# Turning normalised Q with VectorE and DRAM in place of TensorE, in a gated cross-attention block

## The chip, the cores and the metric

One core of a Trainium2 chip runs the whole program once. The metric is device time in microseconds (us), the median of the runs. The engines have their own instruction queues and meet through semaphores: TensorE (PE, with its weight loads PEld), VectorE (DVE), ScalarE (ACT), GpSimd (POOL) and SyncE (SP), which here issues nearly all DMAs.

## The reference

A block in two halves on x (32 batches of 64 rows of 512) with a context of the same shape, all in float32:

```python
x = x + tanh(g_xattn) * xattn(layernorm(x), ctx)
x = x + tanh(g_ffn) * ffn(layernorm(x))
```

`xattn` makes Q (32 heads of 128) from the normalised rows, K and V (8 heads) from context and rows together (128 keys per batch), scales each row of Q and K to unit mean square times a weight, takes softmax over the keys and multiplies by V and by Wo. Four Q heads share a K/V head. `ffn` is a router over three experts (tanh, gelu, silu layers): from each row's normalised values and a ratio of mean absolute values it makes three logits, takes the two best experts of each batch by its first row, and adds their weighted outputs.

## The kernel before

**Tiling.** The 32 batches are handled in pairs (128 rows: two batches of 64), called cells; four cells are a quarter. The program loops over 4 quarters and, in each, over 4 pairs of K/V heads: 16 iterations `it`. An iteration has 8 units `s`: unit s works on cell s % 4 and on K/V head s // 4 of the pair. Units 0 to 3 also project K and V of their cell for both heads (`project_kv`), so they are long; units 4 to 7 are short. All projections are split products: each operand is held as a rounded part (`_hi`) and a rest (`_lo`), and three matmuls make one product (`split_product`, L1374 to L1376). Weights come from DRAM in pieces of 128x512 through a ring of four; ScalarE makes the high part (`high_piece`), GpSimd the low one (`low_piece`, L581).

**One unit of Q.** The order on TensorE in unit i is written out by hand in `iteration`: turn Q of unit i − 1 (`turn_q`, four 128x128 transposes, L1388, into the bank `ps_tq`), project Q of unit i (12 matmuls), in units 1 to 4 turn K of the cell before (`turn_k`, L1402), in long units project K and V (24 matmuls), project the attention output of unit i − 4 (`project_o`, 12 matmuls into `ps_y`), multiply V by the probabilities of unit i − 3 (`weigh_v`, into `ps_o`), and take the scores of unit i − 1 (`scores`, L1426, into `ps_s`). In between, ScalarE squares Q (`q_part`), VectorE adds the epsilon (`sum_q`, L875), GpSimd takes the power (L576), VectorE scales (`scale_q`, L880), TensorE turns, and ScalarE copies the turned Q out of `ps_tq` (`q_turned`, L676).

**One unit of P.** VectorE takes the row maxima of the scores (`row_max`, L912), ScalarE the exponentials (`softmax`, L692), VectorE divides (`normalise`, L917 and L919) and turns the result in blocks of 32x32 (`turn_p`, L925) into `p_blocks`. SP stores that to DRAM (`put_p`, L433) and loads it back in four DMAs that put the blocks in order (`get_p`, L441) into `pT`; ScalarE and VectorE make its two parts (`p_high`, L667, and `p_low`, L885) for `weigh_v`. `o_high` and `o_low` (L671, L889) do the same for the output, and `add_y` (L931) adds its projection to y.

**VectorE's order in a unit** is, before: row_max(i − 2), normalise and turn_p(i − 2), router parts, k_turned, sum_q(i), p_low(i − 3), scale_q(i), turned input rows, K and V parts, add_y(i − 4), scale_k, o_low(i − 3). SP's order in a unit is: put_p, one weight piece, get_p, the other pieces.

**Other work in the loop.** In quarters 0 to 2, units 2 and 3 also turn a normalised row tile and a context tile of the next quarter (`turn_rows`, L1381, also into `ps_tq`). In iterations 4 to 13 the router's statistics of cells that are finished are made in the loop: mean and variance (`gate_stats`), normalising (`gate_apply`, L946), three dot products with the router's columns (`gate_dot`, L954) and the sum of absolute values (`gate_strength` on ScalarE). In quarters 1 and 2 there is one cell per iteration: its statistics are taken in unit 3, and the rest follows in units 4 to 7 ("short"). In iterations 12 and 13 there are two, one in units 0 to 3 ("long") and one as before. The last two iterations run the router's decisions, and behind the loop come the experts for 18 tiles of two batches, whose rows are loaded by `load_tile`.

Of the kernel before, what the change touches and what calls it, by code (L numbers as in the profile page):

```python
# [5 lines left out]
B, S, D = 32, 64, 512  # L6
HEADS, KVH, HD = 32, 8, 128
# [35 lines left out]
def flamingo_block(nc, x, ctx_rows, g_xattn, g_ffn, wq, wk, wv, wo, qnw, knw, gate_w, gate_b, w1, b1, w2, b2, consts, x2_dram, p_dram, out):  # L43
# [15 lines left out]
    with es:  # L59
# [29 lines left out]
        qhat_all = part(GRP)  # L89
        qT = part(GRP).rearrange("p (b g s) -> p b g s", b=NB, g=GRP)  # L90

        pT = part(GRP)

# [3 lines left out]
        qhat = qhat_all.rearrange("p (g d) -> p g d", g=GRP)  # L97
# [31 lines left out]
        hx = [khat_all, qhat_all]  # L129
# [7 lines left out]
        hgt = sb("hgt", [P, NE])  # L137
        gate_stat = sb("gate_stat", [P, 1, 6]), sb("gate_mom", [P, 5, 1]), sb("gate_mean", [P, 1]), sb("gate_vare", [P, 1])
        gate_mean, gate_vare = gate_stat[2:]
        gate_rstd = sb("gate_rstd", [P, 1])  # L140
# [40 lines left out]
        by_tile_ = lambda t: t[:, :, :].rearrange("p b (h i c) -> p (b h) i c", h=2, i=4)  # L181
        pT_view = pT.rearrange("p (i r c) -> p r i c", i=4, r=GRP)
# [8 lines left out]
        def bank(name, n=1):  # L191
# [21 lines left out]
        q_done, kv_done, tq_done, tk_done, s_done, o_done, y_done = (sem(n) for n in (  # L213
            "q_done", "kv_done", "q_transposed", "k_transposed", "scores_done", "o_done", "y_done"))
        q_sq, q_eps, q_pow, q_set = (sem(n) for n in ("q_squared", "q_eps", "q_rsqrt", "qhat_set"))
        k_sq, k_eps, k_pow, k_set = (sem(n) for n in ("k_squared", "k_eps", "k_rsqrt", "khat_set"))
        vhi_set, vlo_set, qT_set, kT_set = (sem(n) for n in ("v_hi_set", "v_lo_set", "qT_set", "kT_set"))
# [4 lines left out]
        g_stats, g_mom, g_eps, g_pow, g_norm, g_dot, g_abs, g_kept, gw_in, gw_in2, f_bias, b1_in, b2_in, s_rows = (sem(n) for n in (  # L222
            "gate_stats", "gate_moments", "gate_eps", "gate_rstd", "gate_xn_set", "gate_dots", "gate_strength", "gate_kept",
# [128 lines left out]
        def gated(it, q):  # L352


            if q in (1, 2):
                return (("short", it - ITS, it - q * ITS),)
            if q == QUARTERS - 1 and not isinstance(it, int):
                return tuple((("long", "short")[j], it * 2 - (2 * GATED - 2 * CELLS) + j, it * 2 - 2 * GATED + j) for j in range(2))
            return ()
# [1310 lines left out]
```

## Time and profile before

| | |
|---|---|
| median of 3 runs | 1675.22 us (1673.75 to 1675.86) |
| the profiled execution | 1674.22 us |
| its span, first to last instruction | 1672.3 us |
| busy: TensorE, VectorE, ScalarE, GpSimd | 97%, 64%, 57%, 41% |
| mean granted TensorE clock | 0.994 |
| moved by DMA | 187.12 MB, 36.0% of the DMA engines' span |

The shares are of the span of the profiled execution. Times in views of the trace count from its first instruction. A row of a timeline gives start, duration, engine, line, operation, what is written and read, and in brackets the idle time before it with what ended that.

### The profile page before, as it was taken

The numbers are of one execution on the slowest core, as the hardware profiler recorded it, in microseconds if no ns is written. First come the engines' busy times: TensorE is split into PE (matmuls) and PEld (weight loads), VectorE is DVE, ScalarE is ACT, GpSimd is POOL, SyncE is SP. The second block draws the span as 40 slices with busy tenths as digits, with TensorE's granted clock in tenths as the row PEclk, the third lists the DMA queues.
The fourth block names the chain that finished last, engine by engine and source line by source line (L and its number), as shares of the span: only waits on it lengthen the run. The fifth ranks groups of instructions, "written<-read, shape, count | busy, mean of one in ns | idle before, by whom it ended". The sixth has DMA issues, their size and how long they took to land.

```text
span 1672.3 us, 29636 instructions
## 1 busy us (share of the span) xinstructions
PE 1615.2 (97%) x8396; PEld 1353.0 (81%) x8396; DVE 1076.1 (64%) x2203; ACT 946.7 (57%) x3543; POOL 685.0 (41%) x604
## 2 busy tenths in 40 slices
PE   6999999999999999999999999999999998899998
PEld 5778888888887878787888888888888887788886
DVE  5666666665656575656666666666666686797764
ACT  4655656565646565656555565656564756555443
POOL 4443535353636353544444453545463544400000
PEclk9999999999999999999999999999999999999999
DMA  4443434242524243434433333434252434411111
GB/s 140 145 146 104 136 95 138 87 146 85 166 88 150 88 130 91 137 114 133 132 114 105 114 112 101 125 112 147 84 166 83 156 98 133 164 45 45 43 45 29
DMA packets 167987, 187.12 MB, mean 112 GB/s; under 512 B 20704, under 2 KB 102880, under 8 KB 167904
## 3 DMA queue, kind: packets, MB, share of 16 engines
q1 hardware_dynamic: 166896, 185.53, 36.0%
q8 instruction: 38, 0.62, 0.1%
q10 hardware_dynamic: 1008, 0.59, 0.1%
q14 instruction: 45, 0.37, 0.1%
HBM read 143.52 MB, written 42.53 MB: 111 GB/s over the span
## 4 chain that ended last, share of the span: by engine, by line
issue 44%; POOL 25%; PE 19%; DVE 6%; ACT 2%; SPq 1%; DMA 1%; POOLq 1%; DVEq 0%; ACTq 0%
POOL w_lo L581 18%; POOL ssk L576 3%; POOL ssq L576 2%; PE ps_kv L1374 2%; PE ps_kv L1376 2%; PE ps_kv L1375 2%; PE ps_o L1374 1%; PE ps_q L1376 1%; PE ps_q L1374 1%; PE ps_o L1376 1%; PE ps_q L1375 1%; PE ps_o L1375 1%; ACT ps_tp L692 1%; PE ps_s L1374 1%; PE ps_s L1376 1%
## 5 line engine op out<-in xcount | busy, mean ns | idle before, releaser
L576 POOL TENSOR_TENSOR ssq<-ssq,half 128x4 f32<-128x4 f32 x128 | 167.3, 1307 | 597.7 <-DVE ssq L875 597.7
L581 POOL TENSOR_TENSOR w_lo<-raw,w_hi 128x512 fp32r<-128x512 f32 x316 | 402.2, 1296 | 2.5 <-ACT w_hi L650 2.5
L692 ACT ACTIVATE ps_tp<-ps_s,nmax 128x128 f32<-128x128 f32 x512 | 173.6, 339 | 224.8 <-DVE nmax L912 224.8
L1374 PE MATMUL ps_kv<-w_hi,kvt_hi 128*128 128x512 f32 x640 | 258.9, 404 | 2.3 <-DVE work L894 2.2
L1376 PE MATMUL ps_kv<-w_hi,kvt_lo 128*128 128x512 f32 x640 | 251.6, 393 | 0.0
L1375 PE MATMUL ps_kv<-w_lo,kvt_hi 128*128 128x512 f32 x640 | 250.2, 391 | 0.0
L1374 PE MATMUL ps_y<-w_hi,parts 128*128 128x512 f32 x512 | 205.4, 401 | 0.0
L1375 PE MATMUL ps_y<-w_lo,parts 128*128 128x512 f32 x512 | 203.5, 397 | 0.0
L1376 PE MATMUL ps_y<-w_hi,parts 128*128 128x512 f32 x512 | 201.4, 393 | 0.0
L650 ACT ACTIVATE w_hi<-raw 128x512 fp32r<-128x512 f32 x316 | 182.6, 664 | 0.6 <-DMA raw<-in_L_ffn_w 0.6
L683 ACT ACTIVATE work<-ps_kv 128x128 f32<-128x128 f32 x256 | 67.1, 276 | 186.6 <-PE ps_kv L1376 186.6
L671 ACT ACTIVATE parts<-ps_o 128x512 fp32r<-128x512 f32 x128 | 76.4, 597 | 159.2 <-PE ps_o L1376 158.2
L1374 PE MATMUL ps_q<-w_hi,kvt_hi 128*128 128x512 f32 x384 | 159.9, 416 | 2.4 <-DVE kvt_lo L863 2.4
L1376 PE MATMUL ps_q<-w_hi,kvt_lo 128*128 128x512 f32 x384 | 151.6, 395 | 0.0
L1375 PE MATMUL ps_q<-w_lo,kvt_hi 128*128 128x512 f32 x384 | 150.3, 391 | 0.0
L1374 PEld LDWEIGHTS ps_kv<-w_hi,kvt_hi 128*128 128x128 f32 x640 | 120.8, 189 | 27.3 <-DVE work L894 4.9
L1376 PEld LDWEIGHTS ps_kv<-w_hi,kvt_lo 128*128 128x128 f32 x640 | 120.5, 188 | 26.7
L1375 PEld LDWEIGHTS ps_kv<-w_lo,kvt_hi 128*128 128x128 f32 x640 | 121.1, 189 | 23.0
L917 DVE RECIPROCAL rinv<-rsum 128x4 f32<-128x4 f32 x128 | 22.7, 178 | 176.6 <-ACT ps_tp L692 176.5
L1426 PE MATMUL ps_s<-work 128*128 128x128 f32 x1024 | 135.7, 276 | 0.0
L1426 PEld LDWEIGHTS ps_s<-work 128*128 128x128 f32 x1024 | 126.0, 192 | 0.1
L880 DVE TENSOR_TENSOR work<-ps_q,ssq 128x512 f32<-128x512 f32 x96 | 66.4, 692 | 75.3 <-POOL ssq L576 74.5
(334 smaller groups left out, 3657.9 us busy)
## 6 DMA issues: line engine op xcount, KB each, us to landing
raw<-in_L_xattn_Wq SPq DMA_DIRECT2D x128, 256.0 KB, 3.0
raw<-in_L_xattn_Wo SPq DMA_DIRECT2D x128, 256.0 KB, 2.7
p_scratch<-work SPq DMA_DIRECT2D x128, 256.0 KB, 2.0
work<-p_scratch SPq DMA_DIRECT2D x512, 64.0 KB, 1.9
raw<-in_L_xattn_Wk SPq DMA_DIRECT2D x30, 256.0 KB, 2.9
raw<-in_L_xattn_Wv SPq DMA_DIRECT2D x30, 256.0 KB, 2.8
raw<-in_L_ffn_w SPq DMA_DIRECT2D x24, 256.0 KB, 2.8
x_scratch<-y SPq DMA_DIRECT2D x4, 1024.0 KB, 5.5
```

The source lines that it names most:

```text
L576: pow_ = lambda out, a, n: nc.gpsimd.tensor_tensor(out, a, half[:, 0:n], ALU.pow)
L581: nc.gpsimd.tensor_tensor(piece_home(w_lo, it, j), raw_piece(it, j), as_fp32(piece_home(w_hi, it, j)), ALU.subtract).then_inc(w_lo_set, 1)
L650: nc.scalar.activation(piece_home(w_hi, it, j), raw_piece(it, j), ACT.Copy).then_inc(w_hi_set, 1)
L671: nc.scalar.activation(oT_hi[:, :, :, :], ps_o[:, :].rearrange("p (b g s) -> p g b s", b=NB, g=GRP), ACT.Copy).then_inc(oThi_set, 1)
L683: last = nc.scalar.activation(khat[:, b, hh, :], kv_all[:, 0, b, hh, :], ACT.Square, accum_out=ssk[:, 0, b * 2 + hh:b * 2 + hh + 1])
L692: last = nc.scalar.activation(prob[:, r, :], ps_s[:, r * HD:(r + 1) * HD], ACT.Exp, bias=nmax[:, r:r + 1], accum_out=rsum[:, r:r + 1])
L880: V.tensor_tensor(qhat[:, :, :], q_bank[s].rearrange("p (g d) -> p g d", g=GRP), ssq[:, 2, :].unsqueeze(2).to_broadcast([P, GRP, HD]), ALU ...
L917: V.reciprocal(rinv[:, :], rsum[:, :]).then_inc(inv_set, 1)
L1374: mm(out, a_hi_, b_hi_, start=k == 0, stop=False)
L1375: mm(out, a_hi_, b_lo_, start=False, stop=False)
L1376: last = mm(out, a_lo_, b_hi_, start=False, stop=k == n - 1)
L1426: last = mm(ps_s[:, r * HD:(r + 1) * HD], qT[:, b, g:g + 2, :].rearrange("p g s -> p (g s)"), kT[:, c, b, hh, :], start=True, stop=True)
```

## The change

Q is no longer turned by TensorE. VectorE scales Q in place in its PSUM bank and turns it there in 32x32 blocks into `q_blocks`; ScalarE's queue stores that to DRAM, and SP loads it back in four DMAs at the head of the next unit. TensorE's scores wait for that load, and its projections for the turn that frees a bank. The copy `q_turned` goes. `add_y` and `o_low` move to behind `row_max` of the next unit (add_y(i − 5), o_low(i − 4)). The router's dot products are taken on the raw rows in units 1 to 3, through a copy in `ps_tq`; mean and scale are applied later, to the three sums (`router_logits`, with column sums from `gate_weights`). `gate_strength` reads the raw row and normalises as it goes, in unit 4 (and 5). The first row tiles of the experts are loaded in halves, one per unit, and the order of the last units is written anew on every engine.

```diff
+            def get_q(turned, half):
+                sp.wait_ge(q_out, turned * 16)
+                sp.wait_ge(s_done, turned)
+                for j in range(4):
+                    src = q_dram[half].rearrange("(i k) (j x) -> j k i x", i=4, j=4)
+                    sp.dma_start(qT[j * 32:(j + 1) * 32, :].rearrange("k (i x) -> k i x", i=4), src[j]).then_inc(q_in, 16)
             def unit_loads(it, s):
+                if since(it, s, 1):
+                    turned = it * UNITS + s if isinstance(it, int) else sp.snap(it * UNITS + s)
+                    get_q(turned, (s + 1) % 2)
...
-                if s == 5:
+                if s == CELLS:
                     sp.wait_ge(tab_set, 1)
                     sp.wait_ge(stat_out, 16)
-                    for t in range(3):
-                        load_tile(t)
+                if s >= CELLS:
+                    load_half((s - CELLS) // 2, s % 2)
+            get_q(N, 1)
+            put_p(N - 1, 0)
...
             def q_part(i, s):
                 act_e.wait_ge(q_done, i + 1)
-                wait(act_e, tq_done, i)
+                wait(act_e, q_out, 16 * i)
...
-            def q_turned(m):
-                act_e.wait_ge(tq_done, m + 1)
-                nc.scalar.activation(qT[:, :, :, :], ps_tq[:, :].rearrange("p (g b s) -> p b g s", g=GRP, b=NB),
-                                     ACT.Copy).then_inc(qT_set, 1)
+            def put_q(i, half):
+                act_e.wait_ge(q_turn, i + 1)
+                act_e.dma_start(q_dram[half], q_blocks).then_inc(q_out, 16)
...
-                    if since(it, s, 1):
-                        q_turned(i - 1)
                     q_part(i, s)
...
                     if since(it, s, 3):
                         o_high(i - 3)
+                    put_q(i, s % 2)
...
-                V.tensor_tensor(qhat[:, :, :], q_bank[s].rearrange("p (g d) -> p g d", g=GRP),
-                                ssq[:, 2, :].unsqueeze(2).to_broadcast([P, GRP, HD]), ALU.mult).then_inc(q_set, 1)
+                heads = q_bank[s].rearrange("p (g d) -> p g d", g=GRP)
+                V.tensor_tensor(heads, heads, ssq[:, 2, :].unsqueeze(2).to_broadcast([P, GRP, HD]), ALU.mult).then_inc(q_set, 1)
+            def turn_q(i, s):
+                dve.wait_ge(q_set, i + 1)
+                turn_blocks(q_bank[s], q_blocks).then_inc(q_turn, 1)
...
+            def gate_dot(q, k, j, e, row, cell):
+                if e == 0:
+                    dve.wait_ge(gw_in, 16)
+                    dve.wait_ge(y_added, cell + (q * (UNITS * ITS) - CELLS + 1))
+                    if not j:
+                        dve.wait_ge(g_kept, k + 1)
+                if e or j:
+                    dve.wait_ge(g_dot, k * NE + e)
+                V.tensor_scalar(ps_tq[:, :], row, 1.0, None, ALU.mult).then_inc(g_copy, 1)
+                dve.wait_ge(g_copy, k * NE + (e + 1))
+                V.tensor_tensor_reduce(out=ps_tq[:, :], in0=ps_tq[:, :], in1=gw_sb[:, :, e], scale=1.0, scalar=0.0,
+                                       op0=ALU.mult, op1=ALU.add, accum_out=hgt[:, j, e:e + 1]).then_inc(g_dot, 1)
...
+            one_cell = {1: ((0, 0), (0, None)), 2: ((0, 1),), 3: ((0, 2),)}
+            two_cells = {1: ((0, 0), (0, 1), (0, None)), 2: ((0, 2), (1, 0), (1, None)), 3: ((1, 1), (1, 2))}
...
                     if since(it, s, 2):
                         row_max(i - 2)
+                    if since(it, s, 5):
+                        if s < 5:
+                            add_y(i - 5, before + (s + 3) % CELLS)
+                        else:
+                            if s == 5:
+                                wait(dve, y_next, q * 16)
+                            add_y(i - 5, q % 2 * CELLS + s - 5)
+                    if since(it, s, 4):
+                        o_low(i - 4)
...
                     scale_q(i, s)
+                    turn_q(i, s)
...
+                    gate_parts(it, q, s)
...
-            def turn_q(m):
-                pe.wait_ge(q_set, m + 1)
-                wait(pe, qT_set, m)
-                for g in range(GRP):
-                    last = nc.tensor.transpose(ps_tq[:, g * P:(g + 1) * P], qhat[:, g, :], ident)
-                last.then_inc(tq_done, 1)
...
             def scores(m, s):
-                pe.wait_ge(qT_set, m + 1)
+                pe.wait_ge(q_in, 64 * (m + 1))
...
                 if s == prep_stage(it, q) + 2:
                     pe.wait_ge(xn_set, p + 1)
-                    pe.wait_ge(qT_set, i)
+                    pe.wait_ge(ctx_lo, p)
+                    if q:
+                        pe.wait_ge(g_dot, it * NE + (2 - ITS * NE))
                     turn_into(ps_tq, xn, lat_t)
                 if s == prep_stage(it, q) + 3:
                     pe.wait_ge(crow_in, it * 16 + 16)
-                    pe.wait_ge(qT_set, i)
+                    pe.wait_ge(lat_lo, p + 1)
+                    if q:
+                        pe.wait_ge(g_dot, it * NE + (3 - ITS * NE))
                     turn_into(ps_tq, xrow, ctx_t)
...
+                    elif 1 <= s <= CELLS:
+                        pe.wait_ge(q_turn, i)
+                    elif since(it, s, 2):
+                        pe.wait_ge(q_turn, i - 1)
                     project_q(i, s, par, first_chunk if start and s == 0 else None)
```

## Rows read from the trace of the kernel before

**Rows 1.** The page's busy line: engine, us, share, instructions.
```profile
PE 1615.2 (97%) x8396; PEld 1353.0 (81%) x8396; DVE 1076.1 (64%) x2203; ACT 946.7 (57%) x3543; POOL 685.0 (41%) x604
```
**Rows 2.** Windows, one unit each: length, engines' busy time, clock, DMA share, GB/s.
```profile
237.91:245.96 8.05, 8.05 (x48) 6.93 (x47) 5.37 (x11) 5.81 (x22) 1.81 (x2) 1.00 0.18 59
253.58:261.17 7.59, 7.59 (x45) 6.53 (x43) 5.04 (x10) 5.81 (x22) 4.76 (x5) 1.00 0.54 170
497.18:506.68 9.50, 8.32 (x48) 6.86 (x47) 6.79 (x19) 5.69 (x22) 1.94 (x3) 1.00 0.15 45
514.82:522.97 8.15, 7.85 (x45) 6.47 (x44) 5.51 (x11) 5.69 (x22) 5.13 (x5) 1.00 0.49 156
```
**Rows 3.** TensorE's timeline, two places behind scores.
```profile
708.08 1.05 PE L1426 MATMUL ps_s<-work 128*128 128x128 f32 x8
708.97 0.62 PE L1388 MATMUL ps_tq<-cst,work 128*128 128x128 f32 x4
709.34 0.47 PE L1374 MATMUL ps_q<-w_hi,kvt_hi 128*128 128x512 f32 x1
...
1424.61 1.05 PE L1426 MATMUL ps_s<-work 128*128 128x128 f32 x8
1425.41 0.48 PE L1374 MATMUL ps_q<-kvt_hi 128*128 x1
```
**Rows 4.** VectorE's timeline in a gated short unit.
```profile
782.09 0.68 DVE L912 TENSOR_REDUCE nmax<-ps_s 128x4 f32<-128x512 f32 x1
...
785.38 0.72 DVE L925 STREAM_TRANSPOSE work<-ps_tp 128x512 f32<-128x512 f32 x1
786.02 0.82 DVE L954 CUSTOM_DVE_ANT_0 work<-rows 128x512 f32<-128x512 f32 x1
...
788.43 0.69 DVE L880 TENSOR_TENSOR work<-ps_q,ssq 128x512 f32<-128x512 f32 x1 [0.90 <-POOL ssq L576]
789.04 0.68 DVE L931 TENSOR_TENSOR y<-ps_y,y 128x512 f32<-128x512 f32 x1
...
790.23 0.68 DVE L912 TENSOR_REDUCE nmax<-ps_s 128x4 f32<-128x512 f32 x1
```
**Rows 5.** VectorE's timeline in an ordinary short unit.
```profile
255.02 0.68 DVE L912 TENSOR_REDUCE nmax<-ps_s 128x4 f32<-128x512 f32 x1
...
259.03 0.17 DVE L875 TENSOR_SCALAR ssq<-ssq 128x4 f32<-128x4 f32 x1
...
260.32 0.69 DVE L880 TENSOR_TENSOR work<-ps_q,ssq 128x512 f32<-128x512 f32 x1
```
**Rows 6.** SP's timeline: P's store and its four loads.
```profile
251.44 0.35 SPq L433 DMA_DIRECT2D p_scratch<-work  x1
...
253.51 1.75 SPq L441 DMA_DIRECT2D work<-p_scratch  x4
```
**Rows 7.** The tile P goes through in DRAM: all its DMAs.
```profile
DMA to landing us min/median/max: 1.7/2.0/3.5
```
**Rows 8.** VectorE's timeline in unit 2 of a gated iteration.
```profile
470.70 0.68 DVE L912 TENSOR_REDUCE nmax<-ps_s 128x4 f32<-128x512 f32 x1
...
476.91 0.69 DVE L880 TENSOR_TENSOR work<-ps_q,ssq 128x512 f32<-128x512 f32 x1 [0.90 <-POOL ssq L576]
480.08 0.69 DVE L869 TENSOR_SCALAR kvt_hi<-ps_tq 128x512 f32 x1 [2.49 <-PE ps_tq L1381]
480.90 0.69 DVE L871 TENSOR_TENSOR kvt_lo<-ps_tq,kvt_hi 128x512 f32 x1
```
**Rows 9.** TensorE's timeline in the same unit.
```profile
469.26 0.38 PE L1426 MATMUL ps_s<-work 128*128 128x128 f32 x2
...
479.30 0.60 PE L1381 MATMUL ps_tq<-cst,rows 128*128 128x128 f32 x4
```
**Rows 10.** TensorE's timeline in the tail.
```profile
1415.09 0.58 PE L1374 MATMUL ps_o<-parts,v_hi 128*128 128x256 f32 x1 [3.71 <-DVE parts L885]
```
**Rows 11.** SP's timeline in the tail: the experts' first row tiles.
```profile
1400.58 7.19 SPq L473 DMA_DIRECT2D y<-x_scratch  x6
```

More of the change, by code:

```diff
@@ L721, in iteration @@
                         high_piece(it, j)
-                    for where, k, _cell in gated(it, q):
-                        if where == "long" and s == CELLS - 1 or where == "short" and s == UNITS - 1:
-                            gate_strength(k)
+                    for j, (k, cell) in enumerate(gated(it, q)):
+                        if s == strength_unit(j):
+                            at = act_e.snap(cell + (q - 1) % 2 * CELLS)
+                            gate_strength(it - ITS, k, j, y[:, bass.ds(at, 1), :].rearrange("p a d -> p (a d)"))
                     if s < CELLS:
@@ L1155, in iteration @@
                         turn_p(i - 2)
-                    for where, k, cell in gated(it, q):
-                        if where == "short" and s == CELLS:
-                            gate_apply(k, gate_row(q, cell))
-                        if where == "short" and s > CELLS:
-                            gate_dot(k, s - CELLS - 1, khat_all)
                     if 1 <= s <= CELLS:
@@ L1173, in iteration @@
                         rows_turned(p, prep_dst(kvt_hi, par, gp, 1), prep_dst(kvt_lo, par, gp, 1), 1)
-                    for where, k, cell in gated(it, q):
-                        if where == "long" and s == 1:
-                            gate_apply(k, gate_row(q, cell))
-                        if where == "long" and 1 <= s < CELLS:
-                            gate_dot(k, s - 1, xrow)
                     for step in chain_steps.get((it, s), ()) if isinstance(it, int) else ():
@@ L1198, in iteration @@
                             step(0)
-                    for where, k, cell in gated(it, q):
-                        if where == "long" and s == 0 or where == "short" and s == CELLS - 1:
-                            gate_stats(q, k, gate_row(q, cell), cell)
                     if start and s == 0:
@@ L1206, in iteration @@
                         first_low(3, 1)
-                    if since(it, s, 3):
-                        o_low(i - 3)
-                    if final and s == UNITS - 2:
+                    if final and s == UNITS - 1:
                         h_rows(0)
@@ L1513, in iteration @@
                             pe.wait_ge(w_lo_set, FIRST_LO if start else it * TURNS + 4 - FIRST_LO)
+                            if not start:
+                                pe.wait_ge(q_turn, i)
                         if start:
```

277 lines of the change are left out of this document (143 added, 134 removed).

## The prediction

> **What bounds the kernel now.** Read the page first. TensorE is busy 97% of the span [rows 1], so the question is where it still waits and what of its own work goes away. The second view is the table of windows, each cut from the start of one unit's score matmuls (L1426) to the start of the next one's. There are 128 units: in each head pair four long ones (units 0 to 3, with the K and V projections) and four short ones (4 to 7). An ordinary short unit takes 7.59 us and TensorE is busy for all of it; unit 4 takes 8.05 with the K turn in it [rows 2]. In the head pairs that also carry the router's work in short units (iterations 4 to 13, ten of them) the same units take 9.50 and 8.15, and TensorE's busy time is 1.2 and 0.3 us short of that. So TensorE bounds the ordinary units and something else bounds forty short ones.
>
> VectorE's timeline shows what. In a gated short unit the row maxima start at 782.09 and again at 790.23, 8.14 later, which is the unit [rows 4]. Between them VectorE turns P, does a router dot product (786.02, 0.82 us), scales Q late (788.43), adds y (789.04), and only then takes the next maxima, though the scores are long there. VectorE's round binds. In an ordinary unit the step behind P's turn (Q's sum of squares, L875) starts 4.01 us after the maxima, the scaling of Q 5.30 after [rows 5].
>
> **The four turns of Q leave TensorE.** With them, scores at 708.08 are followed by the projection at 709.34, 1.26 us. The trace has one place where scores are followed by a projection without turns, in the tail: 1424.61 to 1425.41, 0.80 us [rows 3]. A turn set so costs the bound engine 0.45 us, not the 0.62 of its busy time. The upper bound is that; the lower is the distance from turns to projection, 709.34 − 708.97 = 0.37. I take 0.45 since it is the same pair of operations. Of 128 turns the last lies in the tail, and I count the eight units of the first iteration half, because loads end part of them: 127 − 4 = 123, times 0.45 = **−55.4** (−45 to −57).
>
> **What VectorE takes over.** A block turn of 128x512 from PSUM is there already for P: 0.72 us, and the next instruction starts 0.82 after a producer that it must wait for [rows 4, 8]. Against that, adding y and the low half of the attention output (0.60 each [rows 4]) move from behind the scaling to behind the row maxima, where VectorE now idles for ScalarE's exponentials. New round of a short unit: scaling at 5.30 [rows 5], Q's turn at 6.12, end 6.76. TensorE's new short unit is 7.59 − 0.45 = 7.14. VectorE fits by 0.4. In units where Q's scaling comes late (6.34 after the maxima with the dot's 0.76 in it [rows 4], so 5.6 to 5.7 without) it is 7.1: a tie. ScalarE loses the copy of Q (L676) and gains one DMA issue, 0.35 us for a transfer of that size on SP [rows 6]; it stands behind the copy of the attention output and ahead of the exponentials, where ScalarE waits for the maxima anyway. In units 4 and 5 of the gated iterations the router's pass over |x| now lies ahead of it on ScalarE (it was in unit 7, and 3 for a second cell), which makes that store some 0.5 us late. TensorE's new waits for Q's turn (L1388 gone, its bank read by VectorE) are for the turn of one unit earlier in long units, over 5 us before its use, and two units earlier in short ones: 0.
>
> **Q's trip through DRAM.** The trace shows P's: store to first load 2.07 us, four loads issued in 1.75 [rows 6], a transfer lands 2.0 after its issue at the median, 3.5 at most [rows 7]. For Q: turn over at 6.84 after the maxima, store landed 8.8, last load issued 1.3 later, landed 12.1. Its scores are due two units after the earlier ones, 2 × 7.14 − 1.1 = 13.2 on the same clock (1.1: the maxima start that much after the scores do; see below). About 1 us to spare. The long units have 5 us more. SP's queue: Q's four loads 1.75, P's store 0.35, three weight loads of 0.4, the wait for the store 1.3, P's loads 1.75: 6.4 of 7.14. Queued behind Q's loads is P's store, and behind that the weights; Q's loads start some 1.9 after the maxima and end before P's turn is done at 4.0, so nothing behind them is later than now. The short unit moves half a MB more; its DMA share was 0.54 [rows 2], and p's part of that scaled to Q's gives some 0.8. I put down friction of 0.08 us in 64 short units, **+5**. Bounds: 0, and the whole gain of the short units, 64 × 0.45 = 29.
>
> On this the Trainium skill, page "DMA: Bandwidth & Descriptors", section "Latency and other measured facts", has a warning: memory latency is 0.2 us on average and 2 us at high load. The row's 2.0 us median shows no sign of load. By the page, an estimate, Q's two legs could each cost 1.8 us more; a short unit would grow by (3.6 − 1.0) / 2 = 1.3 and the sum would be 1686.
>
> **The router's products leave the short units.** Removed: (9.50 − 8.05) + 3 × (8.15 − 7.59) = 3.1 us per gated iteration [rows 2], ten times: **−31**. In the long units TensorE hides VectorE's new copies and products (about 1.7 us each), with one exception. The copies use the bank in which TensorE turns the next quarter's rows, and those turns now wait for the product of the same unit, in units 2 and 3 of iterations 4 to 11. In such a unit scores start at 469.26 and the row turns at 479.30, 10.04 later [rows 9]; without Q's turns 9.59. VectorE scales Q 6.21 after the maxima (470.70 to 476.91), the turn follows 0.82 later, the copy 0.64 after that (the spacing 785.38 to 786.02 behind P's turn), the product 0.82 after the copy (as 480.08 to 480.90 [rows 8]) and takes 0.9: over 9.4 after the maxima. The maxima start now 1.44 after the scores; with the additions moved behind them, about 1.1. So the row turns can go at 10.5: 0.9 to 1.25 late, I take 1.0. 16 times: **+16** (0 to +20). What is late next is the output projection, by the same.
>
> In iterations 12 and 13 two cells share one long part: two products per unit, 3.4 us, push VectorE some 1.5 us past the unit, and TensorE waits once per iteration: **+3** (0 to +6). The three extra router steps and the column sums lie in units of the second to last iteration where VectorE has room: 0.
>
> **The tail.** The six row loads block SP for 7.19 us at 1400.58 [rows 11]; P's store sits behind them and TensorE waits 3.71 at 1415.09 [rows 10]; its other gaps up to 1451, and the slower matmuls behind each of them, bring the tail's loss to an estimated 15 us. The change spreads the loads, 1.2 us per unit, but SP's new round (6.4 + 1.2) is then over 7.14, so Q's loads are late by some 0.5 to 1 us in the last units. Between a loss of 3 and the whole 15 I take **−5**.
>
> **Sum.** −55.4 − 31 + 16 + 3 + 5 − 5 = −67.4. The profiled execution took 1674.2 (span 1672.3, 1.9 around it); the runs' median is 1.0 higher, so 1675.2 − 67.4 = **1608**.
>
> **Rivals.**
> 1. Another round takes TensorE's place in the short units. For it: VectorE's tie at 7.1, SP's 6.4 of 7.14. Against: the same rounds have slack now. The short unit stays at 7.6: 1608 + 29 − 5 = 1632 (1620 to 1645).
> 2. More is gained: the products come in time and the tail closes. 1608 − 16 − 10 = 1582 (1578 to 1596). For it: only that VectorE's steps are added up here without overlap.
> 3. Slower, by Q's trip alone. It breaks even if a short unit grows by 73 / 64 = 1.1 us over mine; the trip spans two units, so it must be 2.3 plus the 1.0 spare, 3.3 us, longer than P's shows. Were every leg at P's worst, 3.5 [rows 7], it would be 3.0 longer and the unit 1.0: 1608 + 64 × 1.0 − 5 = 1667; with its 5.3 us of landings and issue doubled, the unit is 2.15 longer: 1608 + 138 − 5 = 1741. For it: half a MB more per short unit. Against: P's legs are at 2.0 in the median through the same stretches. The page's warning above is this case, at 1686; the trace does not bear it out so far.
> 4. The time stays: freed TensorE time is lost to waits of the same size everywhere. Against: TensorE has no gap at all in ordinary units.
>
> **Chances.** Mine (1596 to 1620) 0.57; first 0.21; second 0.13; third 0.06; fourth 0.03. Range 1582 to 1638. About 0.2% is what can be told from no change: faster 0.91, same 0.03, slower 0.06.
>
> **What would show it.** Ordinary short units at 7.1 to 7.2 with TensorE busy throughout; gated ones the same (unit 4 at 7.6); scores to projection 0.8; row turns of units 2 and 3 waiting about 1 us on VectorE's product in sixteen units; the wait of the weighted V on P near zero outside the tail; scores never waiting for Q's loads. The prediction fails if scores wait for Q's loads in most short units, or the maxima start right behind Q's turn with TensorE idle.

## The result, and the profile after

The changed kernel takes 1655.22 us (median of 4 runs, 1653.47 to 1658.34) against 1675.54: a ratio of 0.988, 95% interval 0.9865 to 0.9895. It is faster, by 20 us where 67 were forecast, and 17 us above the range.

The page first. The busy line of the changed kernel (engine, us, share, instructions) answers to [rows 1]:
```profile
PE 1569.7 (95%) x7884; PEld 1302.2 (79%) x7884; DVE 1188.7 (72%) x2355; ACT 895.3 (54%) x3415; POOL 671.5 (41%) x613
```
TensorE's work fell by 45.5 us, but its share fell from 97 to 95%: it waits more than before. Where, the windows show. These are cut at the starts of score matmuls as in [rows 2] (length, busy time of each engine, clock, DMA share, GB/s): units 4 and 6 of iteration 2, then units 4 to 7 of iteration 5.
```profile
237.44:245.04 7.60, 7.60 (x45) 6.52 (x44) 5.26 (x11) 5.33 (x21) 1.69 (x2) 1.00 0.41 123
253.46:261.13 7.67, 7.45 (x38) 6.09 (x38) 5.47 (x10) 4.92 (x21) 3.86 (x4) 1.00 0.70 225
495.11:502.70 7.59, 7.59 (x44) 6.51 (x43) 5.25 (x11) 5.77 (x22) 1.68 (x2) 1.00 0.41 123
502.70:511.21 8.51, 7.34 (x40) 5.99 (x38) 6.80 (x12) 6.26 (x24) 6.99 (x9) 1.00 0.84 250
511.21:519.08 7.87, 7.45 (x39) 6.10 (x39) 5.67 (x10) 5.17 (x21) 3.99 (x5) 1.00 0.69 214
519.08:526.85 7.77, 7.43 (x38) 6.09 (x38) 5.65 (x11) 5.34 (x22) 4.66 (x5) 1.00 0.77 234
```
Unit 4 is what was forecast: 7.59 or 7.60 us with TensorE full, in gated iterations too (9.50 before). Units 5 to 7 are not: TensorE idles 0.2 to 1.2 us in each, and the DMA share is 0.69 to 0.84 where it was 0.49 and 0.54. The list of waits says for what (engine, line, releaser; us in all, times, longest):
```profile
PEld ps_s L1475 <- DMA work<-q_scratch: 35.7, 37, 3.5
PEld ps_tq L1438 <- DVE hgt L993: 16.5, 16, 1.1
PE ps_s L1475 <- DMA work<-q_scratch: 27.6, 30, 3.3
PE ps_tq L1438 <- DVE hgt L993: 9.7, 16, 0.6
```
Scores wait for Q's loads, which the prediction had named as its failure: 35.7 us in the whole run (PEld), beside the 36.3 us by which units 5 to 7 of iterations 1 to 14 exceed the forecast of 7.14 each. The second pair is the forecast wait of the row turns. SyncE's timeline over one such unit answers to [rows 6] (start, us of issue):
```profile
506.38 1.75 SPq L457 DMA_DIRECT2D work<-q_scratch  x4
508.18 0.43 SPq L441 DMA_DIRECT2D p_scratch<-work  x1
508.79 0.41 SPq L404 DMA_DIRECT2D raw<-in_L_xattn_Wv  x1
511.75 1.76 SPq L449 DMA_DIRECT2D work<-p_scratch  x4
513.69 0.41 SPq L404 DMA_DIRECT2D raw<-in_L_xattn_Wv  x1
514.36 0.37 SPq L404 DMA_DIRECT2D raw<-in_L_xattn_Wo  x1
514.92 1.75 SPq L457 DMA_DIRECT2D work<-q_scratch  x4
```
From one set of Q's loads to the next SyncE goes round once: Q's loads, P's store, one weight, a wait until P's store has landed (511.75), P's loads, two weights. Here that takes 8.54 us, since P's store flies 3.5; on the means of iterations 4 to 11 the parts are 1.8 + 2.9 + 1.8 + 1.3 = 7.8 in unit 6, and 1.8 + 2.7 + 1.8 + 1.3 = 7.6 in unit 7, where the last part is one weight and the end of the loop. The prediction had 6.4. What passes through DRAM lands like this (over all DMAs of Q's tile, then of P's, as [rows 7]):
```profile
DMA to landing us min/median/max: 1.7/2.2/5.1
```
```profile
DMA to landing us min/median/max: 1.7/2.1/4.5
```
The medians moved little, as they hold the long units too. In the short units, where it counts, Q's store lands in 2.6 and its last load 2.4 to 3.4 us after its issue (means by unit), both forecast at 2.0.

In the gated unit 2, TensorE's timeline answers to [rows 9]:
```profile
466.42 1.05 PE L1475 MATMUL ps_s<-work 128*128 128x128 f32 x8
467.23 0.48 PE L1431 MATMUL ps_q<-w_hi,kvt_hi 128*128 128x512 f32 x1
...
476.77 0.66 PE L1438 MATMUL ps_tq<-cst,rows 128*128 128x128 f32 x4 [0.60 <-DVE hgt L993]
```
From scores to projection 0.81 (1.26 before; [rows 3]), to the row turns 10.35, where 10.5 was forecast.

The tail lost time. TensorE's timeline there answers to [rows 10], SyncE's to [rows 11], and VectorE's shows what the first gap waits for:
```profile
1391.75 0.76 PE L1431 MATMUL ps_y<-w_hi,parts 128*128 128x512 f32 x1 [4.45 <-DVE y L969]
...
1412.31 0.79 PE L1431 MATMUL ps_kv<-kvt_hi 128*128 x1 [5.85 <-DVE kvt_lo L1298]
```
```profile
1390.31 0.72 DVE L917 STREAM_TRANSPOSE work<-ps_tp 128x512 f32<-128x512 f32 x1
1390.95 0.65 DVE L969 TENSOR_TENSOR y<-ps_y,y 128x512 f32<-128x512 f32 x1
```
```profile
1397.43 1.06 SPq L577 DMA_DIRECT2D raw<-in_L_ffn_w  x2
1406.15 0.33 SPq L441 DMA_DIRECT2D p_scratch<-work  x1
1406.52 0.43 SPq L577 DMA_DIRECT2D raw<-in_L_ffn_w  x1
```
The output projection waits 4.45 us for an addition of y that now stands behind P's turn on VectorE. The second up projection waits for its fourth weight (the profile names VectorE's low half of a row tile; the one that this projection needs was done long before), which SyncE issues only at 1406.52: P's last store now stands ahead of it, and P is turned only at 1406. From the start of the last head pair to the end the execution takes 360.8 us, 346.3 before. Other kernels below with the same tail took 354 to 361, so the loss from there on is 8 to 14 us, the last head pair's own units included.

Means by unit over iterations 4 to 11, from score start to score start:

| unit | 0 | 1 | 2 | 3 | 4 | 5 | 6 | 7 |
|---|---|---|---|---|---|---|---|---|
| before | 13.06 | 13.55 | 13.98 | 13.94 | 9.50 | 8.14 | 8.15 | 8.15 |
| after | 12.69 | 13.07 | 14.36 | 14.34 | 7.59 | 8.66 | 7.80 | 7.53 |

### The profile page after: what moved, and what is told of

Read it like the earlier page. It is cut to its first block, busy times and chain, and to the rows that moved or that the text cites. A ratio compares the mean times of both kernels' runs of the same rounds, so it can differ in the third digit from the quotient of the medians.

```text
span 1653.6 us, 29259 instructions
## 1 busy us (share of the span) xinstructions
PE 1569.7 (95%) x7884; PEld 1302.2 (79%) x7884; DVE 1188.7 (72%) x2355; ACT 895.3 (54%) x3415; POOL 671.5 (41%) x613
## 4 chain that ended last, share of the span: by engine, by line
issue 43%; POOL 25%; PE 18%; DVE 7%; DMA 3%; ACT 2%; SPq 1%; POOLq 1%; DVEq 0%; ACTq 0%
POOL w_lo L606 17%; POOL ssq L601 4%; POOL ssk L601 3%; PE ps_kv L1431 2%; PE ps_kv L1432 2%; PE ps_kv L1433 2%; PE ps_q L1431 1%; PE ps_q L1433 1%; PE ps_q L1432 1%; PE ps_o L1431 1%; PE ps_o L1433 1%; PE ps_o L1432 1%; DVE work L917 1%; PE ps_s L1431 1%; PE ps_s L1433 1%
## 5 line engine op out<-in xcount | busy, mean ns | idle before, releaser
L601 POOL TENSOR_TENSOR ssq<-ssq,half 128x4 f32<-128x4 f32 x128 | 156.8, 1225 | 592.8 <-DVE ssq L908 592.8
L1475 PE MATMUL ps_s<-work 128*128 128x128 f32 x1024 | 140.9, 281 | 28.0 <-DMA work<-q_scratch 27.6
L952 DVE TENSOR_REDUCE nmax<-ps_s 128x4 f32<-128x512 f32 x128 | 88.0, 688 | 102.8 <-PE ps_s L1475 102.8
L1475 PEld LDWEIGHTS ps_s<-work 128*128 128x128 f32 x1024 | 126.1, 193 | 36.3 <-DMA work<-q_scratch 35.7
L689 ACT ACTIVATE work<-ps_q 128x128 f32<-128x128 f32 x384 | 101.3, 281 | 52.0 <-PE ps_q L1433 49.9
```

The source lines that it names most:

```text
L601: pow_ = lambda out, a, n: nc.gpsimd.tensor_tensor(out, a, half[:, 0:n], ALU.pow)
L689: last = nc.scalar.activation(q_blocks[:, g * HD:(g + 1) * HD], q_bank[s][:, g * HD:(g + 1) * HD], ACT.Square, accum_out=ssq[:, 0, g:g + 1])
L952: V.tensor_reduce(nmax[:, :], ps_s[:, :].rearrange("p (r k) -> p r k", r=GRP), AX.X, ALU.max, negate=True).then_inc(max_set, 1)
L1475: last = mm(ps_s[:, r * HD:(r + 1) * HD], qT[:, r * P:(r + 1) * P], kT[:, c, r // 2, hh, :], start=True, stop=True)
```

## The experiments

All numbers of this table are of the same kind: the time and the ratio to the kernel before, units 5, 6 and 7 together (means of iterations 4 to 11; three times the forecast 7.14 is 21.4), and for Q of units 4 to 6 of the same iterations the flight of its store, the wait from that landing to SyncE's first load, and the time from there to the last landing.

| kernel | us | ratio (95%) | units 5 to 7 | store | wait | loads |
|---|---|---|---|---|---|---|
| changed | 1655.2 | 0.988 (0.9865 to 0.9895) | 23.99 | 2.63 | 0.78 | 4.26 |
| quarter weights | 1622.1 | 0.968 (0.966 to 0.970) | 21.87 | 2.35 | 0.45 | 3.45 |
| half weights | 1641.7 | 0.980 (0.978 to 0.983) | 23.16 | 2.40 | 1.05 | 3.74 |
| row tile late | 1664.1 | 0.994 (0.992 to 0.995) | 23.12 | 2.56 | 0.65 | 3.96 |
| row tile early | 1643.1 | 0.981 (0.979 to 0.982) | 23.25 | 2.58 | 0.62 | 4.00 |
| one load of Q | 1641.9 | 0.980 (0.978 to 0.982) | 23.20 | 2.42 | 0.82 | 3.88 |
| the same from ScalarE | 1645.4 | 0.982 (0.980 to 0.983) | 24.07 | 2.33 | 1.29 | 3.72 |
| weights before P | 1735.1 | 1.038 (1.034 to 1.042) | 28.79 | 3.41 | 0.37 | 3.90 |
| P's store from ScalarE | 1674.5 | 0.999 (0.998 to 1.001) | 25.48 | 2.28 | 1.08 | 4.58 |
| one load each | 1646.1 | 0.983 (0.981 to 0.986) | 23.60 | 3.20 | 0.06 | 3.42 |
| one load each, half weights | 1617.3 | 0.965 (0.961 to 0.969) | 21.83 | 2.89 | 0.09 | 2.75 |
| three fixes | 1625.3 | 0.970 (0.968 to 0.971) | 23.05 | 2.65 | 0.55 | 3.90 |
| three fixes, one weight ahead of P | 1661.2 | 0.992 (0.990 to 0.993) | 25.33 | 3.94 | 0.18 | 3.72 |
| three fixes, two weights behind P's store | 1643.9 | 0.981 (0.980 to 0.983) | 24.41 | 3.72 | 0.02 | 3.50 |
| three fixes, P's store from ScalarE | 1651.5 | 0.986 (0.984 to 0.988) | 24.84 | 2.29 | 0.81 | 4.35 |

**A quarter of the weights.**
```diff
-                sp.dma_start(dst, src).then_inc(ld[j % RING], 16)
+                sp.dma_start(dst[0:P // 4], src[0:P // 4]).then_inc(ld[j % RING], 16)
```


> Each weight load inside the head pairs brings only the first 32 of 128 partitions (the other rows of the pieces keep old weights, so the projections are not the reference's). Number and order of SyncE's instructions stay. Theory (Q's loads wait in the DMA behind the weight pieces issued just ahead of them): Q's last load lands 2.0 to 2.3 us after its issue in units 4 to 7 instead of 2.4 to 3.3, the scores no longer wait for it, units 5 to 7 of iterations 1 to 14 fall from 7.5 to 9.0 us to 7.15 to 7.35, the 36 us over 7.14 shrink under 10, the time is near 1627. Rival A (SyncE's own round and the order of its issues is too long): the units stay within 0.2 us, 1655. Rival B (the 512-byte pieces of Q's own four loads are slow): landings stay over 2.4, time over 1648.

Measured 1622.1. Units 5 to 7 of iteration 5, windows as above:
```profile
491.90:499.19 7.29, 7.29 (x41) 5.99 (x39) 6.25 (x12) 5.56 (x23) 5.76 (x8) 1.00 0.68 200
499.19:506.47 7.28, 7.28 (x39) 6.13 (x39) 5.64 (x11) 5.32 (x21) 4.64 (x5) 1.00 0.55 174
506.47:513.66 7.19, 7.19 (x41) 6.03 (x39) 5.76 (x11) 5.32 (x21) 4.78 (x5) 1.00 0.58 170
```
TensorE is full again: with the bytes gone the units are 7.2 to 7.3, so neither VectorE's nor ScalarE's round holds them. Over units 5 to 7 of iterations 1 to 14 the excess over 7.14 falls from 36.3 to 7.0 us. SyncE's orders are the same in number and place.

**The row tile in another place,** first later, then (`s == CELLS - 1`) earlier.
```diff
-                    if x and s == CELLS:
+                    if x and s == UNITS - 1:
                         load_x(it + 1)
```


> The load of the next row tile (256 KB) is issued behind the loads of unit 7 instead of unit 4; nothing else. Theory of the backlog: only the scores of unit 5 gain, since Q's loads there stand behind two weight pieces and this tile: unit 5 of iterations 1 to 10 falls from 8.7 to 9.0 us to about 7.75 (what iterations 12 and 13 without a row tile show), units 6 and 7 stay within 0.2: minus 9 to 12 us, 1643 to 1646. Rival A (SyncE's issue time): one issue of 0.65 us less ahead of Q's loads, unit 5 falls by 0.65 at most: minus 6. If the tile is then late for VectorE's row statistics in unit 0, unit 0 grows by the same and nothing is gained.

> The next row tile is loaded behind the loads of unit 3, not 4 (nor 7): its store buffer is free from the turn of the context rows in unit 3. Theory of the backlog: Q's loads of unit 4 no longer have the tile ahead of them and the tile is in time: unit 5 of iterations 1 to 10 falls from 8.7 to 9.0 us to 7.6 to 7.75, unit 1 stays at 13.07 (it rose to 14.78 where the tile came behind unit 7): minus 9 to 12 us against the changed kernel's 1655. Rival: SyncE's wait for the turn of the context rows holds back Q's loads of unit 3 (2.1 us of slack before their scores): unit 4 grows and the gain is lost.

In both, unit 5 falls by 1.0 (8.66 to 7.62 and 7.68), and unit 6 grows by 0.2. Behind unit 7 the tile is too late: unit 1 grows from 13.07 to 14.78, and VectorE's statistics wait for it (list of waits of that kernel),
```profile
DVE bnst L881 <- DMA rows<-in_x: 45.7, 11, 5.9
```
so the kernel is 9 us slower than the changed one; behind unit 3 it is in time, and 12 us are gained. A transfer of 256 KB moved by one unit is worth that.

**Is it the queue, or the engines behind it?** First SyncE issues the weights ahead of P's loads; then Q comes back in one load; then ScalarE issues that load.
```diff
-                for where, j in coming[:1]:
+                for where, j in coming:
                     load_piece(where, j)
                 if since(it, s, 2):
                     get_p(turned, s % 2)
-                for where, j in coming[1:]:
-                    load_piece(where, j)
```


> SyncE issues all weight pieces of a unit ahead of P's loads, so P's loads and their wait stand between the weights and Q's next loads. Theory of the backlog: what counts is how long before Q's loads the weights were issued, so Q's loads land in 2.0 to 2.4 us instead of 2.4 to 3.3; units 5 to 7 shrink by 0.3 to 0.8 each, if P's loads, now later by about 1.3 us and behind the weights themselves, are still in time: minus 10 to 25 us. Rival (bytes in all, not the order): P's loads now take the delay and hold SyncE, the units stay within 0.2.

Refuted, by 80 us. Q's loads no longer hold the scores, but P's hold the weighted V (two lines of its list of waits; 18.0 for the second in the changed kernel):
```profile
PEld ps_s L1473 <- DMA work<-q_scratch: 1.0, 3, 0.6
PEld ps_o L1429 <- DVE parts L923: 105.8, 54, 3.7
```
```diff
-                for j in range(4):
-                    src = q_dram[half].rearrange("(i k) (j x) -> j k i x", i=4, j=4)
-                    sp.dma_start(qT[j * 32:(j + 1) * 32, :].rearrange("k (i x) -> k i x", i=4), src[j]).then_inc(q_in, 16)
+                sp.dma_start(qT, q_dram[half]).then_inc(q_in, 16)
...
```


> Q comes back in one load of 128 rows of 2 KB instead of four loads of 512-byte pieces; the same bytes in the order stored (the scores are of a Q in the wrong order). Theory of the backlog: issue shrinks from 1.3 to 1.4 us to 0.35, landing behind the weights stays 2.4 to 3.3; the trip is 1.0 us shorter and units 5 to 7 fall by about half of it each: minus 25 us at most, 1630 to 1640. Rival B (small pieces are the load): landings fall to 2.0 to 2.2 as well, and weights land sooner: minus 30 us or more, units at 7.2.

Three issues are gone, but the landing is late (3.7 to 4.1 us behind weights, 2.55 in long units): the trip is 0.55 us shorter, the time 13 us. So the lateness is not that of the small pieces.
```diff
                 wait(act_e, q_out, 16 * i)
+                if not (isinstance(i, int) and i == 0):
+                    act_e.wait_ge(s_done, i)
+                    act_e.dma_start(qT, q_dram[(s + 1) % 2]).then_inc(q_in, 16)
...
```


> As the run with one load of Q (same bytes, order of storage, so the scores are of a Q in the wrong order), but ScalarE issues the load on its own queue, ahead of its sums of squares of the next unit. This tells what in the DMA Q's load waits for. Theory (the load waits behind the weights of SyncE's queue, issued before it): on another queue it lands in 2.5 to 2.7 us, as in the long units, not 3.7 to 4.0; units 5 to 7 fall from 7.65 to 8.0 us to 7.2 to 7.4, scores do not wait, 1655 falls to 1622 to 1630. Rival (the 16 DMA engines are simply full in short units, whichever queue asks): it still lands in 3.4 or more, the units stay at 7.6 to 8.0, near 1642.

The theory of the queue falls: on ScalarE's queue, with no weight ahead in it, Q's load lands in 3.4 to 4.3 us (means of units 4, 5 and 6), as on SyncE's in 3.7 to 4.1. So what it waits for lies behind the queues. The Trainium skill, page "DMA: Bandwidth & Descriptors", section "Queues, rings and completion order", says that SyncE's and ScalarE's queues each own a ring on the same 16 engines, which take turns between rings; this run agrees, with 3.4 to 4.3 us from the one queue and 3.7 to 4.1 from the other.

**Products first, and the tail.** The router's products ahead of P's normalising in all gated units; then only in units 2 and 3 and behind K's copy; then the tail.
```diff
                         turn_p(i - 2)
                     if 1 <= s <= CELLS:
                         k_turned(it, s - 1)
+                    if q in (1, 2) and s in (2, 3):
+                        gate_parts(it, q, s)
                     sum_q(i)
...
```


> VectorE does the router's copy and product ahead of the normalising of P (while it would wait for the exponentials) instead of behind Q's turn. Theory: the turns of the next quarter's rows in units 2 and 3 of iterations 4 to 11 no longer wait for the product; these units fall from 14.35 to 13.5: 16 times 0.85 = minus 13.6 us, 1641. Rival: Q's scaling and turn come 1.7 us later in these units and P's turn 1 us later; if one of them then ends a wait (TensorE waits for Q's turn of the unit before, or the weighted V for P), less than 5 us are gained.

> Only in units 2 and 3 of iterations 4 to 11 the router's copy and product go ahead of Q's sum of squares, right behind the copy of the turned K (in the run before they went ahead of P's normalising, in all units, and held up that copy of K). Theory: the row turns no longer wait, units 2 and 3 fall from 14.35 to 13.5 or 13.6, nothing else moves since Q's turn has 5 us to spare in long units: 16 x 0.75 to 0.85 = minus 12 to 14 us, 1641 to 1643. Rival: K's scaling and the low half of V, now not later, were not the limit, but Q's turn 1.7 us later delays something: less than 5 us.

The first made it slower than before (1681.5; ratio 1.0044, 1.0026 to 1.0062): units 2 and 3 fell to 13.64, but K's copy, now late, held the K projection, and unit 1 took 15.95. From its list of waits:
```profile
PEld ps_kv L1431 <- DVE work L934: 42.6, 36, 2.7
```
In its second place the edit does what was expected: units 2 and 3 at 13.53 and the sum of units 5 to 7 as it was, 13.3 us by the units and 18 by the timing (1637.1; 0.9775, 0.9759 to 0.9792).
```diff
-                if k == 3:
+                if k == 4:
                     put_p(N, 1)
-                if k == 4:
+                if k == 6:
                     get_p(N, 1)
...
+            add_y(N - 5, CELLS + 3)
             o_low(N - 4)
...
             turn_p(N - 2)
-            add_y(N - 5, CELLS + 3)
```


> Only the tail: VectorE adds y of the fifth to last unit ahead of the row maxima of the second to last, and SyncE issues the last P's store and loads ahead of late weights 4 and 6 again, not 3 and 4. Theory: the wait of 4.45 us of the output projection for that addition and the wait of 5.85 us of the second up projection for its weight go: minus 7 to 11 us, 1644 to 1648. Rival: another wait (Q's last loads behind the row tiles, P's trip) takes their place within 10 us: minus 0 to 4.

1642.2 (0.9795, 0.9779 to 0.9812), 13 us less. The waits of 4.45 and 5.85 are gone, with 2.0 and 3.7 in their place. From the start of the last set of score matmuls but one to the end, the thirteen kernels here with the old order took 266.2 to 268.9 us (mean 267.8), the five with the new one 261.7 to 263.1 (mean 262.5): some 5 us of the 13 are the tail's. The other 8 no trace shows; the profiled execution of this kernel was the longest of its five, 1650.6. The two edits were not run apart.

**The fixes together, and what could be added.**

> The three edits that helped one by one, together: row tile behind unit 3's loads, router products of units 2 and 3 ahead of Q's sum of squares, the two orders in the tail. If their gains are of different places they add: 12 + 13 (18 by the timed runs) + 13 = 38 to 43 us off 1655, 1612 to 1617. Rival: they share a wait (the tail's gain came partly from other units), 1622 to 1630.

1625.3: 30 us under the changed kernel and 50 under the one before, the fastest kernel here that leaves nothing out. Busy line of its page, and units 5 to 7 of iteration 5:
```profile
PE 1563.3 (96%) x7884; PEld 1301.9 (80%) x7884; DVE 1191.4 (73%) x2355; ACT 895.3 (55%) x3415; POOL 671.0 (41%) x613
```
```profile
495.68:503.29 7.61, 7.34 (x41) 5.99 (x39) 6.56 (x12) 5.80 (x24) 6.09 (x9) 1.00 0.75 228
503.29:510.69 7.40, 7.40 (x39) 6.09 (x39) 5.43 (x11) 5.09 (x21) 4.43 (x5) 1.00 0.77 243
510.69:518.24 7.55, 7.46 (x40) 6.10 (x39) 5.90 (x11) 5.38 (x22) 4.90 (x5) 1.00 0.76 234
```
The gains of the three timed runs add to 43, together they give 30. By the units, 12 (units 5 to 7) and 13 (units 2 and 3) are there in full, and the tail's 5 make the sum.

Then, on top of them, weights in other places of SyncE's order: one ahead of P's store, and in another kernel two behind it.
```diff
+                early = len(coming) - 2 if s >= CELLS and len(coming) > 2 else 0
+                for where, j in coming[:early]:
+                    load_piece(where, j)
                 if since(it, s, 2):
...
                     put_p(turned, s % 2)
-                for where, j in coming[:1]:
+                for where, j in coming[early:early + 1]:
                     load_piece(where, j)
...
```
```diff
+                early = max(1, len(coming) - 1)
-                for where, j in coming[:1]:
+                for where, j in coming[:early]:
                     load_piece(where, j)
...
```


> The three edits, and in short units SyncE issues the first weight between Q's loads and P's store and the second behind P's store, so one weight, not two, stands between P's loads and Q's next loads. Theory of the queue: Q's loads land 0.3 to 0.6 us sooner, units 5 to 7 fall by 0.2 to 0.4 each, P's loads (some 1.5 us of slack before ScalarE takes them) are later by about 1 us and still in time: 8 to 15 us less than without. Rival: P's loads become the late ones, as where all weights went ahead of them: the short units grow to 8.0 or more.

> The three edits, and in short units two weights, not one, are issued while SyncE waits for P's store, one, not two, behind P's loads. Theory of SyncE's round: it falls by 0.62 to 6.9 us; if P's loads, behind one more weight, still land before ScalarE takes them (about 1.5 us to spare), units 5 to 7 go to 7.25 to 7.45, 1625 falls to 1612 to 1618. Theory of the bytes: whatever is issued behind weights lands late, P's loads take what Q's loads no longer do; units stay at 7.5 to 8.0 or grow as in the run with all three ahead of P: 1625 or more.

Both theories that forecast a gain fell. Q's loads land sooner (3.72 and 3.50 us from the first issue, 3.90 without the move), but its store, from ScalarE's own queue, now meets the weights and lands in 3.7 to 3.9 us, and P's loads are late: the weighted V waits 62.5 and 61.4 us for P, 23.0 without the move. Moving an issue moves the lateness to another leg.

**Half the weights.**
```diff
-                sp.dma_start(dst, src).then_inc(ld[j % RING], 16)
+                sp.dma_start(dst[0:P // 2], src[0:P // 2]).then_inc(ld[j % RING], 16)
```

> As the run with a quarter of the weight rows, with half of them (64 of 128 partitions; the other rows keep old weights). So far one load of Q lands late from either queue, and ScalarE's store of Q, on a queue of its own, is late where weights fly beside it: the 16 engines serve all, and a transfer issued while weights are in flight takes their time too. Theory: lateness goes with the bytes in flight, so half the weights give about half of the excess of units 5 to 7 that a quarter took away (Q's last load landing 2.1 to 2.6 us, units of iterations 4 to 11 near 7.8, 7.5 and 7.35), 1632 to 1640. Rival (a fixed price of each weight load, or of its place in the order): the units stay at 8.0 to 8.6, 1650. Second rival (all that counts is that the engines are not full): half is as good as a quarter, 1620 to 1626.

Only 0.8 of the 2.1 us that a quarter gives. Q's last loads land in 2.0 to 2.5 us, but now they are issued 1.05 us after their store has landed, as SyncE is not back from P. A part of that is the edit's own doing: a load of 64 weight rows takes SyncE longer to issue than one of 128 or of 32. One order of each kernel, here and with a quarter (0.41 for the same order of the changed kernel, above):
```profile
509.35 0.60 SPq L404 DMA_DIRECT2D raw<-in_L_xattn_Wv  x1
```
```profile
501.63 0.38 SPq L404 DMA_DIRECT2D raw<-in_L_xattn_Wv  x1
```
Over units 5 to 7 of iterations 4 to 11 the mean is 0.55 us for half a piece, 0.40 for a whole one and 0.38 for a quarter. With three weights to a round (two in unit 7), half the weights make SyncE's round 0.3 to 0.45 us longer by their issues alone, so this run does not tell what half the bytes are worth.

**P's store from ScalarE,** on the changed kernel and on the three fixes.
```diff
-                    put_p(turned, s % 2)
...
                     q_part(i, s)
+                    if since(it, s, 2):
+                        act_e.wait_ge(p_turn, i - 1)
+                        act_e.dma_start(p_dram[s % 2], p_blocks).then_inc(p_out, 16)
```


> ScalarE issues P's store on its own queue, behind its sums of squares, instead of SyncE behind Q's loads; bytes, sizes and order of the rest stay. Theory (SyncE's serial round binds: Q's loads 1.85, P's store to landing 2.6 with one weight inside it, P's loads 1.85, two weights 1.25 = 7.55 us): P's store no longer waits for Q's loads and its flight starts 0.5 us earlier; Q's loads find their store just landed (the wait behind it falls from 0.4 to 1.4 us to under 0.3), units 6 and 7 of iterations 4 to 11 fall from 7.8 and 7.5 to 7.2 to 7.5; minus 6 to 12 us on 1655. Rival (the engines' time for the bytes alone): Q's last loads land as late as before, units within 0.15, 1653 to 1658. Second rival: the extra issue makes ScalarE late (low half of P, low half of O) and the units grow.

> The three edits that add, and P's store from ScalarE. Theory of SyncE's round: units 5 to 7 of iterations 4 to 11 at 7.25 to 7.5 (7.54, 7.96, 7.55 without), 10 to 15 us off 1625: 1610 to 1616. Rival (bytes alone): 1622 to 1628. Second rival (ScalarE late): over 1630.

The second rival held in both, 19 and 26 us slower than without: in units 5 to 7 Q's turn ends 0.5 us later, and the weighted V waits 54.7 us where it waited 18.0 (60.9 for 23.0 on the three fixes). P's store itself also lands later, on the changed kernel in 3.1 to 4.2 us where it took 2.6 to 3.4, so which of the two delays P is not shown. Between the other two theories this decides nothing.

**Two limits?** One load each for Q (as above) and P, then with half the weights as well.
```diff
-                for j in range(4):
...
+                sp.dma_start(pT, p_dram[half]).then_inc(p_in, 16)
...
```


> Q and P each come back in one load of 128 rows of 2 KB in the order stored (scores and weighted V are of blocks in the wrong order); bytes, weights and row tile as in the changed kernel. SyncE's round falls from 7.55 to some 5.1 us. Theory of SyncE's round: Q's load is issued within 0.2 us of its store's landing (0.4 to 1.4 in units 5 to 7 of the changed kernel, 0.9 to 1.3 with one load of Q alone), units 6 and 7 of iterations 4 to 11 fall to 7.2 to 7.4, unit 5 to 7.6: minus 20 to 26 us on 1655. Theory of the bytes: the one load lands 3.7 or later behind the weights and P's store 3.5, units 7.6 to 8.0 as with one load of Q alone, 1640 to 1645.

> One load each for Q and P (blocks in the wrong order) and half of every weight piece (64 of 128 partitions, the rest old). Alone, the first took away SyncE's wait (Q's load issued within 0.2 us of its store's landing) but the three units 5 to 7 of iterations 4 to 11 kept 23.6 us, since the loads and stores now landed in 2.5 to 3.8; the second took away the late landings (2.0 to 2.5) but kept 23.2, with Q's loads issued 1.4 to 1.6 late. Theory (two limits that tie, SyncE's round and the engines' time): together the three units fall to 21.7 to 22.2, near the 21.9 of a quarter of the weights; 1655 falls to 1622 to 1630. Rival (a third limit, VectorE's or ScalarE's round): they stay at 22.8 to 23.2, 1640.

One load each takes SyncE's wait away (0.06 us), and the units stay at 23.60: stores take 3.20, and P is late (40.3 us). With half the weights as well they fall to 21.83, the scores wait for Q twice in the whole run (list of waits), and TensorE is nearly full (windows of units 5 to 7):
```profile
PEld ps_s L1471 <- DMA work<-q_scratch: 1.4, 2, 1.1
```
```profile
491.77:498.94 7.17, 7.17 (x41) 6.03 (x40) 6.12 (x12) 5.56 (x23) 5.65 (x8) 1.00 0.66 223
498.94:506.44 7.50, 7.43 (x40) 6.04 (x39) 5.77 (x11) 5.33 (x21) 4.79 (x5) 1.00 0.62 199
506.44:513.62 7.18, 7.18 (x41) 6.04 (x40) 5.73 (x11) 5.33 (x21) 4.75 (x5) 1.00 0.61 196
```
Half the weights give 0.8, one load each 0.4, both 2.2, and a quarter of the weights 2.1 by itself. So SyncE's issues alone do not hold the units: without most of them the landings still do. The bytes in flight are cause enough: with three quarters of the weights gone and every order in its place, 29 of the 36 us of lateness go. SyncE's round is no limit apart from them, as it contains the landing of P's store. In units 5, 6 and 7 of the changed kernel that store takes 3.4, 2.8 and 2.6 us and the round 8.5, 7.8 and 7.6; with a quarter of the weights 2.5, 2.2 and 2.2, and the round 7.3, 7.2 and 7.1. With half of them the round is 7.9, 7.7 and 7.4, the longer issues included. Whether the round would still be too long with half the bytes and issues of the old length, no run shows.

## Why the prediction was wrong, step by step

- **Turns leave TensorE, 0.45 each:** right. Scores to projection 0.81; unit 4 at 7.59, units 1 of iterations 4 to 11 shorter by 0.48.
- **Router products out of the short units, −31:** right in mechanism. VectorE's round no longer shows there.
- **Row turns wait 1.0 us 16 times, +16:** right; 0.85 each (13.53 without, 14.36 with), and shown by moving the product.
- **Iterations 12 and 13, +3:** missed; units 1 to 3 take 13.07 to 13.09 and wait for nothing; unit 4 takes 8.01 and 8.06 where the others take 7.59, with the weighted V waiting for P, 0.9 us in all.
- **Friction of Q's trip, 0.08 us in 64 units, +5:** this is the step that failed. Units 5 to 7 of iterations 1 to 14 are 36.3 us over 7.14, where 42 × 0.08 = 3.4 was forecast. Three sizes in it were off: landings, taken at P's median of 2.0, are 2.6 for Q's store and 2.4 to 3.4 for its last load; SyncE's round, 6.4, is 7.6 to 8.5, as P's store flies 2.6 to 3.4 and two weights take 1.3, not 0.8; and Q's loads do not find SyncE at once. The trip from store to last landing is 7.7 us for 5.3: 0.6 longer by the store, 0.8 by SyncE and 1.0 by the loads. By the prediction's own rule for its third rival, (2.4 − 1.0) / 2 = 0.7 us per unit; measured 0.86. The bound, 29, was too low as well: it let a unit fall back to 7.6 and no further, yet unit 5 took 8.66. The row tile behind unit 4's loads, 1.0 us of it, was in the trace of before and in no term.
- **The weighing of the page:** the Trainium skill, page "DMA: Bandwidth & Descriptors", section "Latency and other measured facts", let memory latency rise to 2 us at high load; it would have given 1686. The legs rose by 0.6 and by 0.4 to 1.4: the direction is the page's, the size a fifth to three quarters of it.
- **The tail, −5:** wrong in sign, +8 to +14. Only the spread of the row loads was costed; the new orders on VectorE and SyncE, where an addition went behind P's turn and a weight behind P's last store, were in the diff and not walked through.
- **Account:** 33 us of the short units; 17 to 23 of the last head pair and the tail (+8 to +14, where −5 for the tail and −4 for the turns of these eight units were forecast); less 2 for iterations 12 and 13 and 2 for the row turns: 45 to 51. The miss is 47.
- **Rivals:** the third (Q's trip) has the mechanism, at a smaller size than any that it priced (1667 to 1741). The first (another round binds, 1632) named SyncE's round, which grew past the unit by the late landing of P's store in it. The time lies between them at 1655.

What stays open: where 8 of the 13 us of the tail's edits lie, what half the bytes are worth without the longer issues, and whether the short units can reach 7.2 with all their bytes.

## What to carry to other kernels

A trip through DRAM that replaces work of the bound engine is to be costed at the DMA share it will itself create, and against the whole round of the queue that issues it, waits for landings included. Where the round of a queue contains a landing, orders and bytes are not two limits apart, and an experiment on one of them has to be read for what it does to the other: here loads of half the size took longer to issue. When a diff reorders a tail, each engine's new order is walked through against what the others wait for.

## What the runs showed of the hardware

A store of 256 KB that lands in 2.0 us in long units lands in 2.4 to 3.9 in short ones, more the more weights are issued around it, though it is the only transfer on ScalarE's queue. One load of 256 KB in rows of 2 KB takes 0.35 us to issue and lands in 2.55; four of 64 KB in pieces of 512 bytes take 1.75 and land in 2.0 each, so in long units the last lands 3.35 after the first issue: 0.8 us between the two forms. A weight load of 64 rows takes SyncE 0.55 us to issue, one of 128 rows 0.40 and one of 32 rows 0.38.
